# An adaLN block with eight experts: expert weights kept for both batches, the output gate moved to the sums, late last layer as three fp32r products

## The diff under test

- The fp32r halves of w1 and w2 of all eight experts stay in SBUF, so the second batch uses them again; w3 is loaded whole, once, in the prologue.
- w3 is no longer multiplied by the output gate; ScalarE multiplies by it when it takes the sums out of PSUM.
- From visit 3 on VectorE reads layer two from PSUM and makes max(h, -b2) x cw in one instruction, where ScalarE had made relu(h + b2) and VectorE had multiplied by cw. The b2 x cw that this leaves out goes through w3 into the b3 rows, by eight products in the prologue.
- The b3 product is one fp32r product over 32 stacked rows.
- From visit 8 on the last layer is three fp32r products: ScalarE makes the upper half of h2, VectorE both lower halves; GpSimd has nothing to do there.

```diff
-        w12_parts = sb("w12_parts", [P, 3, 2, 2, O], f32r)
-        w3s = sb("w3s", [P, 2, O])
-        w3g = sb("w3g", [P, 4, O])
-        b3g = sb("b3g", [NX, B, O])
+        w12_first = sb("w12_first", [P, 3, 2, 2, O], f32r)
+        w3_sb = sb("w3_sb", [P, NX, O])
+        b2_neg = sb("b2_neg", [P, NX])
+        b2_diag = sb("b2_diag", [P, NX, 4, NX])
+        b3_whole = sb("b3_whole", [4 * NX, 2, O])
+        b3_halves = sb("b3_halves", [4 * NX, 2, O], f32r)
+        b3_mask = sb("b3_mask", [4 * NX, 2])
+        b3_stack = sb("b3_stack", [4 * NX, O], f32r)
...
+        h2_parts = sb("h2_parts", [P, 4, 2, W], f32r)
+        w12_later = sb("w12_later", [P, NX - 3, 2, 2, O], f32r)
+        w3_parts = sb("w3_parts", [P, NX, 2, O], f32r)
+        cw_parts = sb("cw_parts", [4 * NX, GB, W], f32r)
...
             sp.dma_start(w_out_sb[:, :], w_out).then_inc(late_in, 16)
             sp.dma_start(gate_wT[:, :], gate_w).then_inc(late_in, 16)
             sp.dma_start(gate_b_bc[:, :], gate_b.partition_broadcast(P)).then_inc(late_in, 16)
-            sp.dma_start(b3_sb[:, :], b3).then_inc(late_in, 16)
+            for k in range(4):
+                sp.dma_start(b3_rows[k * NX:(k + 1) * NX, :], b3).then_inc(b3_in, 16)
+            sp.dma_start(w3_sb[:, :, :], w3.rearrange("n d o -> d n o")).then_inc(w3_in, 16)
+            sp.dma_start(b2T[:, :, None], b2.rearrange("n (d u) -> d n u", u=1), allow_slow_non_contiguous=True).then_inc(b12_in, 16)
+            sp.dma_start(b1T[:, :, None], b1.rearrange("n (d u) -> d n u", u=1), allow_slow_non_contiguous=True).then_inc(b12_in, 16)
...
-            def raw_last(v):
-                e, slot = v % NX, v % 2
-                sp.dma_start(w3s[:, slot, :], w3[e, :, :]).then_inc(w3_slot[slot], 16)
-
             def next_weights(v):
                 sp.wait_ge(w_split, v - 1)
                 raw_weights(v)
-                sp.wait_ge(w3_rdy, v - 1)
-                raw_last(v)
...
                 raw_weights(v)
-                raw_last(v)
-            sp.dma_start(b1T[:, :, None], b1.rearrange("n (d u) -> d n u", u=1), allow_slow_non_contiguous=True).then_inc(b12_in, 16)
-            sp.dma_start(b2T[:, :, None], b2.rearrange("n (d u) -> d n u", u=1), allow_slow_non_contiguous=True).then_inc(b12_in, 16)
...
-                if v >= 2 and v + 3 < VISITS:
+                if v >= 2 and v + 3 < NX:
                     next_weights(v + 3)
...
+            def bias_columns():
+
+                pool.wait_ge(b12_in, 32)
+                link(nc.gpsimd.memset(b2_diag[:, :, :, :], 0.0))
+                link(nc.gpsimd.affine_select(out=b2_diag[:, :, :, :], in_=b2_diag[:, :, :, :], compare_op=ALU.not_equal,
+                                             fill=1.0, base=0, pattern=[[1, NX], [0, 4], [-1, NX]],
+                                             channel_multiplier=0))
+                link(nc.gpsimd.tensor_scalar(b2_neg[:, :], b2T[:, :], -1.0, None, ALU.mult))
+                nc.gpsimd.tensor_tensor(b2_diag[:, :, :, :], b2_diag[:, :, :, :],
+                                        b2T[:, :, None, None].to_broadcast([P, NX, 4, NX]), ALU.mult).then_inc(b2_rdy, 1)
...
+            def bias_rows():
+
...
+                link(nc.gpsimd.tensor_tensor(whole, b3_whole[:, 1, :], b3_rows[:, :], ALU.add))
+                link(nc.gpsimd.tensor_scalar(hi, whole, 0.0, None, ALU.add))
+                link(nc.gpsimd.tensor_tensor(lo, whole, hi.bitcast(f32), ALU.subtract))
+                link(nc.gpsimd.tensor_scalar(b3_whole[:, 0, :], hi.bitcast(f32), b3_mask[:, 0:1], None, ALU.mult))
+                link(nc.gpsimd.tensor_scalar(b3_whole[:, 1, :], lo.bitcast(f32), b3_mask[:, 1:2], None, ALU.mult))
+                nc.gpsimd.tensor_tensor(b3_stack[:, :], b3_whole[:, 0, :], b3_whole[:, 1, :],
+                                        ALU.add).then_inc(b3_rdy, 1)
+
...
-            def split_weights(v):
-
-                part, slot = v % 3, v % 2
-                pool.wait_ge(w_slot[slot], 16 * 2 * (v // 2 + 1))
-                if v >= 3:
-                    pool.wait_ge(h2_mm, 2 * (v - 3) + 2)
+            def split_weights(e):
+
+                slot = e % 2
+                pool.wait_ge(w_slot[slot], 16 * 2 * (e // 2 + 1))
+                if e == 3:
+                    pool.wait_ge(av_mm, STEPS)
                 whole = w12[:, slot, :, :].rearrange("p l n -> p (l n)")
-                hi, lo = (w12_parts[:, part, half, :, :].rearrange("p l n -> p (l n)") for half in range(2))
+                hi, lo = ((w12_first[:, e, half, :, :] if e < 3 else w12_later[:, e - 3, half, :, :]
+                           ).rearrange("p l n -> p (l n)") for half in range(2))
                 nc.gpsimd.tensor_tensor(hi, whole, zeros[:, 0:1].to_broadcast([P, 2 * O]), ALU.add).then_inc(w_hi, 1)
-                pool.wait_ge(w_hi, v + 1)
+                pool.wait_ge(w_hi, e + 1)
                 nc.gpsimd.tensor_tensor(lo, whole, hi.bitcast(f32), ALU.subtract).then_inc(w_split, 1)
 
-            def scale_last(v):
-
-                pool.wait_ge(w3_slot[v % 2], 16 * (v // 2 + 1))
-                if v >= 4:
-                    pool.wait_ge(h3_mm, 2 * (v - 4) + 2)
-                nc.gpsimd.tensor_tensor(w3g[:, v % 4, :], w3s[:, v % 2, :], gates[:, 1, v // NX, :],
-                                        ALU.mult).then_inc(w3_rdy, 1)
-
-            def weights(v):
-                split_weights(v)
-                scale_last(v)
+            def split_last(n):
+
+                some = slice(n * NX // 2, (n + 1) * NX // 2)
+                pool.wait_ge(w3_in, 16)
+                link(nc.gpsimd.tensor_tensor(w3_parts[:, some, 0, :], w3_sb[:, some, :],
+                                             zeros[:, 0:1, None].to_broadcast([P, NX // 2, O]), ALU.add))
+                nc.gpsimd.tensor_tensor(w3_parts[:, some, 1, :], w3_sb[:, some, :],
+                                        w3_parts[:, some, 0, :].bitcast(f32), ALU.subtract).then_inc(w3_rdy, 1)
 
...
+                if u == 0:
+                    bias_columns()
...
                 if u == 6:
-                    nc.gpsimd.tensor_tensor(b3g[:, :, :], b3_sb[:, None, :].to_broadcast([NX, B, O]),
-                                            gates[0:NX, 1, :, :], ALU.mult).then_inc(b3_rdy, 1)
+                    output_gates()
+                if u == 7:
+                    bias_masks()
                 if u in (8, 10, 15):
-                    weights({8: 0, 10: 1, 15: 2}[u])
-                if u == 16:
-                    scale_last(3)
+                    split_weights({8: 0, 10: 1, 15: 2}[u])
+                if u == 9:
+                    bias_rows()
...
-            for v in range(5, VISITS):
-                split_weights(v)
-                scale_last(v - 1)
-                if v in (5, 6):
-                    split_rows(GB + v - 5)
-            scale_last(VISITS - 1)
+            for e in range(5, NX):
+                split_weights(e)
+                if e in (5, 6):
+                    split_rows(GB + e - 5)
+            for n in range(2):
+                split_last(n)
...
             for g in range(1, G):
                 v_by_heads(g)
+            act.wait_ge(b3_mm, 1)
+            nc.scalar.copy(b3_whole[:, 1, :], B3_SUM).then_inc(b3_raw, 1)
...
+            def upper_half(v, j):
+
+                act.wait_ge(h2_scaled, 2 * v + j + 1)
+                if 2 * (v - SPLIT) + j >= 4:
+                    act.wait_ge(h3_mm, 2 * (v - 2) + j + 1)
+                nc.scalar.copy(h2_hi(v, j), h2(v, j)).then_inc(h2_upper, 1)
+
...
+            def gate_stack(b):
+
+                if b > 0:
+                    act.wait_ge(h3_mm, 2)
+                for g in range(b * GB, (b + 1) * GB):
+                    ins = nc.scalar.copy(cw_parts[:, g % GB, :], ps[0:4 * NX, cwT_bank(g), :])
+                ins.then_inc(cw_split, 1)
...
-                nc.scalar.copy(hT[:, cols(g)], ps[:, 4 + g, :]).then_inc(accT_rdy, 1)
+                nc.scalar.activation(hT[:, cols(g)], ps[:, 4 + g, :], ACT.Identity, bias=zeros[:, 0:1],
+                                     scale=gb_cols[:, 2, g // GB:g // GB + 1]).then_inc(accT_rdy, 1)
+
+            def other_layer(s, j):
+
+                if s < ASIDE:
+                    hidden2(s, j)
+                if s >= SPLIT:
+                    upper_half(s, j)
...
             hidden1(0, 0)
             gate_columns(0)
             hidden1(0, 1)
+            gate_stack(0)
...
-                hidden2(s, 0)
+                other_layer(s, 0)
...
                     gate_columns(1)
+                    gate_stack(1)
                 if s + 1 < VISITS:
                     hidden1(s + 1, 1)
-                hidden2(s, 1)
+                other_layer(s, 1)
...
-                if s == NX + BEHIND:
+                if s == NX + BEHIND + 1:
+                    act.wait_ge(gb_rdy, 1)
                     sums_out(0)
                     sums_out(1)
...
             def weigh(v, j):
 
```

(131 more changed lines are left out.)

50 lines of the change are left out of this document (29 added, 21 removed).

## What the kernel has to compute

```python
mod = (_silu(c) @ wmod).reshape(2, 6, 1, -1)
sa, ca, ga, sb, cb, gb = (mod[:, i] for i in range(6))
ga = (2 * (ga >= 0) - 1) * jnp.maximum(jnp.abs(ga), 0.25)
gb = (2 * (gb >= 0) - 1) * jnp.maximum(jnp.abs(gb), 0.25)
h = _layernorm(x) * (1 + ca) + sa
x = x + ga * attention(h)
h = _layernorm(x) * (1 + cb) + sb
probs = softmax(h @ gate_w.T + gate_b)
cw = probs of the 2 best experts, 0 elsewhere
for e in range(8):
    t = relu(h @ w1[e] + b1[e])
    t = relu(t @ w2[e] + b2[e])
    y = y + cw[..., e:e+1] * (t @ w3[e] + b3[e])
return x + gb * y
```

## Where the time went without the edit

| what | value |
|---|---|
| time, median of 3 runs | 449.1 us (447.83 to 452.42) |
| the profiled execution's own time | 452.0 us |
| its span | 450.1 us |
| granted TensorE clock, mean | 0.981 |
| busy TensorE / VectorE / ScalarE / GpSimd | 428.8 / 393.8 / 361.5 / 159.3 us |
| chain that ended last, by engine | VectorE 56%, TensorE 31%, GpSimd 4%, issue 4%, ScalarE 2% |

### Profiler output for the unedited kernel

How to read it: one execution, slowest core, us unless ns; L and a number is a source line. 1 busy time by engine, 2 the same in 40 slices (tenths; PEclk the granted TensorE clock), 3 DMA queues, 4 the chain that set the end, 5 groups by cost and what they waited for, 6 DMA issues and landing times.

```text
span 450.1 us, 9986 instructions
## 1 busy us (share of the span) xinstructions
PE 428.8 (95%) x3662; PEld 172.0 (38%) x3662; DVE 393.8 (88%) x516; ACT 361.5 (80%) x561; POOL 159.3 (35%) x320
## 2 busy tenths in 40 slices
PE   8797999999999999999999999999999999989996
PEld 8543222222222222222222222222254475755663
DVE  4799899999999999999999999999964589787574
ACT  1774798989989899888999989989877585777782
POOL 5872776131331221421212112122125146745420
PEclk9998899999999999999999999999998799999999
DMA  5134011202112032130212212120000043426443
GB/s 159 30 46 68 4 27 22 38 10 39 22 26 34 13 39 41 27 51 16 38 37 30 30 17 39 19 31 8 6 7 5 1 164 123 123 79 194 123 149 90
DMA packets 26314, 22.77 MB, mean 51 GB/s; under 512 B 8804, under 2 KB 21130, under 8 KB 26266
## 3 DMA queue, kind: packets, MB, share of 16 engines
q1 hardware_dynamic: 23178, 20.99, 21.6%
q0 software_dynamic: 2528, 0.43, 0.6%
q10 hardware_dynamic: 560, 0.72, 0.5%
HBM read 13.33 MB, written 1.11 MB: 32 GB/s over the span
## 4 chain that ended last, share of the span: by engine, by line
DVE 56%; PE 31%; POOL 4%; issue 4%; ACT 2%; DMA 1%; DVEq 0%; ACTq 0%; POOLq 0%
DVE tile_max L782 49%; PE ps L1111 7%; PE ps L1201 5%; PE ps L1097 4%; PE ps L1177 4%; PE ps L1187 3%; PE ps L1079 3%; DVE xn L775 1%; DVE neg_max L789 1%; DMA x_sb<-in_L_attn_qkv_dram 1%; POOL rstd L418 1%; PE ps L1025 1%; DVE stats L760 1%; DVE h2T L852 1%; ACT probs L662 1%
## 5 line engine op out<-in xcount | busy, mean ns | idle before, releaser
L782 DVE TENSOR_REDUCE tile_max<-ps 128x2 f32<-128x1024 f32 x256 | 295.7, 1216 | 7.8 <-PE ps L1079 7.7
L662 ACT ACTIVATE probs<-ps 128x1024 f32<-128x1024 f32 x341 | 265.0, 808 | 41.1 <-PE ps L1097 36.3
L1111 PE MATMUL ps<-probs,VS 128*9 128x256 f32 x2048 | 144.8, 386 | 0.0
L1097 PE MATMUL ps<-QS,KS 51*128 51x512 bf16 x512 | 137.3, 389 | 1.5 <-ACT probs L662 0.7
L1079 PE MATMUL ps<-KS,QS 48*128 48x512 bf16 x512 | 119.3, 388 | 10.3 <-DVE tile_max L782 4.9
L1111 PEld LDWEIGHTS ps<-probs,VS 128*9 128x9 f32 x2048 | 39.6, 90 | 80.3 <-issue 52.4
L447 POOL DMA_DIRECT2D QS<-max_rows x64 | 35.6, 557 | 82.5 <-ACT max_rows L639 82.5
L1097 PEld LDWEIGHTS ps<-QS,KS 51*128 51x128 bf16 x512 | 34.0, 94 | 66.5 <-issue 34.4
L1079 PEld LDWEIGHTS ps<-KS,QS 48*128 48x128 bf16 x512 | 25.6, 93 | 77.8 <-DVE tile_max L782 48.7
L437 POOL TENSOR_TENSOR max_parts<-neg_max,zeros 128x8 bf16<-128x8 f32 x32 | 6.3, 196 | 119.3 <-DVE neg_max L789 119.2
L844 DVE TENSOR_TENSOR h_parts<-h1T,h_parts 128x512 fp32r<-128x512 f32 x32 | 23.0, 723 | 17.7 <-ACT h_parts L700 17.7
(11 more groups left out here) (134 smaller groups left out, 346.6 us busy)
## 6 DMA issues: line engine op xcount, KB each, us to landing
q_parts<-cw_rows_dram SPq DMA_DIRECT2D x16, 512.0 KB, 4.1
w<-in_L_ffn_w_dram SPq DMA_DIRECT2D x32, 64.0 KB, 3.1
attnT<-o_sb SPq DMA_DIRECT2D x126, 8.0 KB
KS<-k_parts SPq DMA_DIRECT2D x30, 48.0 KB
QS<-q_parts SPq DMA_DIRECT2D x30, 48.0 KB
x_sb<-in_L_attn_qkv_dram SPq DMA_DIRECT2D x4, 256.0 KB, 5.3
QS<-max_rows POOLq DMA_DIRECT2D x64, 3.0 KB, 1.8
w3s<-in_L_ffn_w_dram SPq DMA_DIRECT2D x16, 64.0 KB, 1.9
```

The costliest lines, as they stand in the source:

```text
L662: nc.scalar.activation(probs[:, first % NH:first % NH + wide, :], ps[:, bank:bank + wide, :], ACT.Exp, scale=SCALE).then_inc(probs_rdy, wide)
L782: nc.vector.tensor_reduce(tile_max[:, (i // KT) % 4, i % KT, :], ps[:, bank:bank + 2, :], AX.X, ALU.max).then_inc(tile_done, 1)
L1097: mm(ps[:, ST0 + h % 3, :], KS[r:r + ROWS, slot, kt * P:(kt + 1) * P], QS[r:r + ROWS, slot, half * HALF:(half + 1) * HALF], start=True, st ...
L1111: ins = mm(ps[c * 32:c * 32 + D + 1, AV, 0:QW], VS[:, 2 * n + a, kt, 0:D + 1], probs[:, (2 * i + a) % NH, q * QW:(q + 1) * QW], start=(kt ...
```

## Measured

Run time went up by 1.6%.

The kernel after the change takes 456.6 us (median of 4 runs, 455.46 to 458.8) against 449.65 us for the kernel before (4 runs, 447.83 to 452.42); the ratio is 1.0155, interval 1.0088 to 1.0223. One kernel's executions differ with the mean clock that TensorE was granted (before: 447.82 us at 0.996, 452.4 at 0.981, 453.4 to 454.0 at 0.977; after: 455.46 and 455.94 at 0.981, 457.26 at 0.978, 458.8 at 0.974), so at an equal clock the change costs 3 to 3.5 us. Most of the rest of the 7 us is which executions were drawn: 51 later ones of the kernel before have a median of 453.35 us, 3.25 us under 456.6 us. A ratio leaves out executions over 1.5% above the fastest of their kernel, a median does not.

A forecast was written before the change was run, and what follows sets the result against it. TensorE was taken to bound the late expert stage. Savings of 2.7 + 2.0 + 1.0 us less 2.5 us of additions gave 3.2 us less, so 446 us was predicted, range 440.5 to 451.5.

The forecast's parts named there:

- the late last layers: Late expert stage, TensorE: three one-pass products at 0.69 us replace the 0.86 us fp32 last layer; sixteen half visits save 2.7 us.
- the b3 products: Expert stage, TensorE: one pass over stacked rows takes about 0.25 us instead of 1.05 plus 0.20 us; two save 2.0 us.
- ahead of the late visits: Expert stage before the late visits: less weighing time beside GpSimd and a hidden activation that falls away save 1 us.
- additions: Costs of 2.5 us: about 0.5 second routing, 1 added ScalarE copies at the expert stage's start, 1 prologue bias products and copy.
- The comparison of rates: Late half visits: VectorE's three operations, 0.60 us apart, need 1.8 us, under TensorE's new 2.08 us; ScalarE's are no longer.
- strongest way to slower: Prologue: early loads and GpSimd's bias columns delay first row scores 5 to 8 us, late visits drift on VectorE; about 454 us.

## Review

### Why the prediction was wrong

**The main cause of the outcome.** At an equal clock the kernel became 3 to 3.5 us slower, and its expert stage 3.37 us longer; two waits that the change brought or lengthened hold most of that. First, VectorE's four normalising operations of the last 512 tokens alternate with GpSimd's operations, and the change put longer ones beside them: 3.71 us instead of 2.80 us. TensorE stood 3.45 us for them instead of 0.84 us, and then ran at the lower clock (0.73, 0.50 and 0.92 in three stretches of 2 us, 1.00 before). Second, TensorE stood 2.44 us for the first batch's sums, which ScalarE takes out behind a late visit's upper half; before the change it turned them back without a wait. With GpSimd made to wait for the normalisation, the stage from the first batch's gate transposes to the end fell by 2.45 us; with the sums turned back half a step later it fell by 1.74 us; with both it fell from 94.92 to 91.07 us (91.55 us before the change), and the kernel took 452.35 us against 452.17 us of the kernel before, a ratio of 1.0021 (0.9987 to 1.0055). Two limits belong to this. Holding GpSimd back takes away contention that the kernel before had as well (1.11 us for the four operations instead of 2.80 us), so it wins more than the change lost there. And the other half of the measured 7 us does not come from the expert stage: the four executions of the kernel before were fast ones, at 449.65 us, as 51 later ones have a median of 453.35 us.

**The sum.** Forecast were 446 us, 3.2 us less: 2.7 from the late last layers, 2.0 from the b3 products and 1.0 ahead of the late visits, against 2.5 of additions. What came was 3 to 3.5 us more at an equal clock.

**The step that failed first: VectorE and GpSimd ahead of the late visits.** The forecast counted 1 us of gain there, because it read the change as less GpSimd work beside VectorE and one ScalarE operation less. The stretch up to the second batch's gate products instead grew by 3.98 us: 1.4 us because the normalising operations start later, 0.9 us because they last longer, and 1.7 us in the stretch at the lower clock behind TensorE's stand. Of the late start, 0.5 us went when ScalarE's copies of the stacked gates were moved behind the first visit; the forecast had 1 us for these copies. The other 0.9 us were not traced to a cause. 1.5 us of the 3.98 us were given back before the second batch's gates were transposed, 1.35 us of it by a wait for these gates that TensorE had before the change and no longer has. The forecast saw the contention in the 1.10 us weighing, but priced it by how much GpSimd does, not by which operation stands beside which. The rows were there: the four operations took 2.80 us before the change, next to 0.61 + 0.74 + 0.46 + 1.04 us of GpSimd, and with GpSimd made to wait they take 1.11 us. Taking the 0.46 us one out moves everything behind it one place up.

The Trainium skill, page "SBUF — State Buffer", section "Who interferes with whom", states that `tensor_scalar` can run in a mode that takes the port pair shared with GpSimd, and that whoever issues first holds the pair for the whole instruction while the other waits. The trace agrees: GpSimd started 0.12 us ahead in both kernels, and the four `tensor_scalar` operations took 3.71 us beside 3.62 us of GpSimd operations and 1.11 us with none beside them. The page "TensorE: Matmul & The Clock Gate" of the Trainium skill, section "HAM oscillation — how this bites in real kernels", states that a wait between groups of products can throttle TensorE again, so that the next group starts at the lower clock. The traces agree in part: the clock was 0.50 behind a stand of 3.45 us, and in three further executions behind stands of 3.45 to 3.89 us, and 1.00 behind one of 0.88 us; but with the late last layers put back to fp32 TensorE stood 3.46 us at the same place and the clock stayed at 1.00, which made the stage 0.86 us shorter up to the second batch's gate transposes.

**The late visits: work mis-sized, and the bound moved.** The forecast counted 2.7 + 2.0 = 4.7 us on the path. The price of the new half visit was right, 2.04 us against a forecast of 2.08 us. TensorE's work from the second batch's first b3 product on shrank by 2.98 us. With the late last layers put back to fp32 it was 30.18 us, so the rest of the change took away 31.05 - 30.18 = 0.87 us, where 2.0 us were counted for the b3 products, and the last layers gave 2.11 us, where 2.7 us were counted. Each b3 product takes 0.42 us in the chain, not 0.25, the 0.20 us that lengthen the product behind it stayed, and the turning back of the first batch's sums takes 1.32 us, not 1.04. None of the 2.98 us came to the end: TensorE was idle for 3.70 us of that stretch, never before, and it became 0.66 us longer up to the end of the kernel. Put back to fp32, the late last layers made it 0.88 us shorter, as ScalarE then has no upper halves ahead of the sums and TensorE's wait for these is 0.48 us. With the three products kept and the sums turned back later, the wait is 0.41 us, and up to the end of the last product this stretch takes 30.15 us against 30.67 us with fp32. So the three products are worth 0.5 us once the wait is gone, not 2.7 us.

**The comparison of rates.** The forecast set VectorE's 1.8 us for a half visit under TensorE's 2.08 us, so that TensorE would stay the bound. Measured were 1.87 us, so the step held as a rate. What it left out is that a half visit now goes weighing on VectorE, upper half on ScalarE, lower half on VectorE, product, and that VectorE has a margin of only 0.17 us per half visit to make good a delay with. TensorE's wait for the sums and the turning back stopped VectorE for 3.60 us (1.93 us with the sums turned back later), two operations that add the sums back took 1.20 us more of it at 434.89 us, and from there the chain stayed on VectorE to the end. With both waits mended the chain still leaves TensorE at 436.5 us, and TensorE still idles 1.97 us late.

**The prologue, and the other side.** The forecast's strongest way to slower, early loads holding up the first row scores by 5 to 8 us, was not there: they start at 20.80 us in both kernels. It named about 454 us for it; the time came near that for another reason. The bias products (2 x 1.06 us), for which 1 us was counted together with their copy, cost about 0.1 us where they stand: from the first to the second joined row maximum VectorE took 11.21 us with the change, and 11.09 us in the kernel before with two dummy products fewer, whose execution had the lower clock at the same place. What the forecast left out of the prologue is what the change takes away there. With two gate-row products gone TensorE stood 2.17 us instead of 1.78 us ahead of the first row scores, the clock fell to 0.50 behind that, and the first joined maximum came 4.54 us later (34.94 against 30.40 us). Taking two dummy products from the kernel before did the same by itself: a stand of 2.13 us, a clock of 0.50, the first joined maximum at 34.82 us, and a time 0.7% longer (0.2 to 1.2%).

**What stays open.** Whether the lower clock in the prologue adds to the change's cost was not shown. All seven profiled executions with the change or with edits of it had 0.50 from 24 to 28 us, behind stands of 2.17 to 3.49 us, and the kernel before with its stand of 1.78 us had 1.00. But two more dummy products left the stand at 2.80 us, so the change with a short stand was not run, and the kernel before lost the clock elsewhere (0.60 from 40 to 48 us, 0.52 from 345 to 355 us). With both waits mended the mean clock over 10 runs was 0.982, against 0.981 over 13 runs of the kernel before, so over whole executions no loss of clock shows there. Open is too why the clock stayed at 1.00 behind one of five stands of 3.45 to 3.89 us ahead of the last normalised rows.

### What to carry to other kernels

Where VectorE and GpSimd alternate, list the operations of each in order before taking one out: the price of VectorE's is set by the GpSimd operations that come to stand beside them, and less work can put a longer one there. Price a removal from the bound engine only up to the next engine's margin: here 2.98 us of TensorE's work went and none of it came out, because VectorE, with 0.17 us to spare per half visit, could not make good a 3.60 us stop; with the wait behind that stop gone, 0.5 us of the 2.1 us that three products save over fp32 came out. When a producer moves (here ScalarE, later in its order), move the consumer's place in TensorE's order with it.

### What the runs showed of the hardware that was not expected

- TensorE stood 3.45 to 3.89 us at one place in five executions: behind four of the stands the clock was 0.50, behind one of 3.46 us it stayed at 1.00.
- Four `tensor_scalar` operations of 128 x 128 took 1.11, 2.80 and 3.71 us; the two longer times are those of the four GpSimd operations beside them (2.85 and 3.62 us), one for one.
- Executions of the kernel before took from 447.8 us at a mean granted clock of 0.996 to 454.0 us at 0.977; stretches at the lower level came at 21 us, at 42 us or at 345 us in different executions and kernels. A difference of 1% needs the clock beside each time, or a stretch of the kernel that is compared from instruction to instruction: the expert stage without the change took 91.55 and 91.49 us in executions with spans of 450.1 and 454.3 us.
